# Four attention maxima placed elsewhere in VectorE's program, one of them in the following turn

### Which function is being tuned?

```python
x = x + gnn0(layernorm(x), adj, ...)     # ahead of the main loop
x = x + ffn0(layernorm(x), ..., edges)   # graph attention over 524288 edges gates 4 experts
x = x + gnn1(layernorm(x), adj, ...)     # below, then a feed-forward part
x = x + ffn1(layernorm(x), ...)          # a shared expert and a router to 2 of 8 experts

# gnn1: 8 heads of 16
scores = einsum("bhqd,bhkd->bhqk", q * scale, k)
scores = where(allowed[:, None], scores, -inf)
attn = softmax(scores, axis=-1)          # maximum, exponential, sum
ctx = einsum("bhqk,bhkd->bhqd", attn, v)
```

### What does the change do?

Block 0's maximum moves behind the normalisation sums of F, block 1's ahead of the Newton steps, and block 2's behind the last edge groups of the turn. Block 3's maximum and exponentials move into the next turn, behind its first edge group. ScalarE's exponentials of blocks 1 and 2 are moved to match. No operation is added or left out.

```diff
 # ScalarE
-                def exp(q):
-                    act.wait_ge(VD.sem, VD.at(d, f"max{q}"))
+                def exp(q, c=d):
+                    act.wait_ge(VD.sem, VD.at(c, f"max{q}"))
...
                 if E:
+                    exp(3, e)
                     probs_T(AE2, e, "PT3a", TE2, pT)
...
                     probs_T(AD, d, "PT0b", TD, pT)
+                    exp(1)
                 if F:
                     act.wait_ge(VF.sem, VF.at(f_, "norm3"))
...
-                if D:
-                    exp(1)
                 first_group(3)
...
+                other_groups(3)
                 if D:
                     exp(2)
-                other_groups(3)
-                if D:
                     probs_T(AD, d, "PT2a", TD, pT)
                     probs_T(AD, d, "PT2b", TD, pT)
-                    exp(3)
 # VectorE
-                def greatest(q):
-                    vec.wait_ge(TD.sem, TD.at(d, f"sc{q}"))
-                    sig(VD, d, f"max{q}", vec.tensor_reduce(nmax[:, q, :], pS[:, :, :], AX, ALU.max, negate=True))
+                def greatest(q, c=d):
+                    vec.wait_ge(TD.sem, TD.at(c, f"sc{q}"))
+                    sig(VD, c, f"max{q}", vec.tensor_reduce(nmax[:, q, :], pS[:, :, :], AX, ALU.max, negate=True))
...
                 first_group(0)
+                if E:
+                    greatest(3, e)
                 if D:
                     vec.wait_ge(TG.sem, TG.at(bounds[0], "sums_of_last"))
...
                 first_group(2)
-                if D:
-                    greatest(0)
                 if F:
                     vec.wait_ge(AF.sem, AF.at(f_, "n2"))
...
                     moments(cF, lambda q: at_block(f_, q), mv_two[:, 0:Q, :])
+                if D:
+                    greatest(0)
                 if H:
                     vec.wait_ge(TH.sem, TH.at(h, "down"))
...
+                if D:
+                    greatest(1)
                 if E or F:
                     newton(cN, mv_two[:, :, 1], nb_two[:, 0, :], nb_two[:, 1, :], nb_two[:, 2, :], nbi_two[:, :], rs_two[:, :])
...
-                if D:
-                    greatest(1)
                 first_group(3)
                 if D:
                     context(VD, cD, d, 0, TD)
-                    greatest(2)
                 other_groups(3)
                 if D:
+                    greatest(2)
                     context(VD, cD, d, 1, TD)
...
-                if D:
-                    greatest(3)
                 if F:
                     vec.wait_ge(TF.sem, TF.at(f_, "router"))
```

### What did one profiled run look like?

One profiled execution on the slowest core, in us unless ns is written; L12 is line 12 of the kernel. 1 busy time (PEld: TensorE's weight loads), 2 busy tenths in 40 slices (PEclk: granted clock), 3 DMA queues, 4 the chain that ended last, 5 costly groups with the idle time before them and its releaser, 6 DMA issues.

```text
span 5561.7 us, 110311 instructions
## 1 busy us (share of the span) xinstructions
PE 4239.6 (76%) x26354; PEld 2997.3 (54%) x26418; DVE 3556.5 (64%) x9822; ACT 2184.4 (39%) x4483; POOL 2699.4 (49%) x2719
## 2 busy tenths in 40 slices
PE   1777777777337888888888888888888887159993
PEld 1555555555225566656566565656656565137772
DVE  8898878887546767676766767676676764102223
ACT  1555555554202344334333433434343344024441
POOL 0000000000277777777667566766676637755552
PEclk8888878888656777777777777777777777579997
DMA  3010000010533333333333333333333322244447
GB/s 114 31 36 31 31 35 29 31 36 27 98 59 64 69 65 71 62 70 63 62 64 63 68 61 69 62 67 61 63 68 63 68 53 82 80 123 140 139 140 229
DMA packets 461605, 395.62 MB, mean 71 GB/s; under 512 B 136734, under 2 KB 361838, under 8 KB 460542
## 3 DMA queue, kind: packets, MB, share of 16 engines
q1 hardware_dynamic: 236478, 183.37, 11.3%
q0 software_dynamic: 86656, 68.38, 11.2%
q10 hardware_dynamic: 137920, 137.36, 8.7%
HBM read 259.90 MB, written 96.50 MB: 64 GB/s over the span
## 4 chain that ended last, share of the span: by engine, by line
PE 38%; DVE 29%; issue 15%; POOL 7%; ACT 5%; DVEq 4%; DMA 2%; ACTq 1%; SPq 0%; POOLq 0%
PE p L1363 5%; PE pS L1167 4%; DVE spare L1404 4%; POOL columns L653 4%; PE pS L1009 3%; POOL xslot L668 3%; PE psG L1356 2%; PE pS L1356 2%; PE p L1132 2%; PE p L1021 2%; DVE X L1845 2%; PE psG L1115 2%; PE p L1179 1%; PE p L985 1%; PE p L1174 1%
## 5 line engine op out<-in xcount | busy, mean ns | idle before, releaser
L653 POOL DMA_INDIRECT columns<-node_rows,spare x2048 | 2095.1, 1023 | 771.8 <-issue 767.8
L1404 DVE TENSOR_TENSOR spare<-spare 128x2048 f32<-128x2048 f32 (+1 forms) x442 | 748.9, 1745 | 33.7 <-ACT spare L703 27.1
L617 POOL PARTITION_ALL_REDUCE gmall<-gmx x1 | 2.3, 2312 | 1395.8 <-DVE gmx L1591 1395.8
L1115 PE MATMUL psG<-dm,words 128*128 x6939 | 326.9, 170 | 178.4 <-DVE words L1695 107.0
L1132 PE MATMUL p<-spare,Og 128*128 x2304 | 378.4, 212 | 63.7 <-DVE spare L1767 34.4
L1115 PEld LDWEIGHTS psG<-dm,words 128*128 (+1 forms) x6939 | 290.1, 100 | 246.1 <-issue 221.5
L679 POOL DMA_INDIRECT yrows<-big,small x288 | 282.8, 982 | 270.5 <-DVE sm L1948 198.2
L695 ACT ACTIVATE spare<-p 128x512 f32<-128x512 f32 x256 | 153.0, 598 | 663.3 <-PE p L1174 629.5
L1179 PE MATMUL p<-vext,spare 128*128 128x17 f32 x2048 | 348.2, 317 | 75.3 <-DVE bufC L1791 42.3
L1179 PEld LDWEIGHTS p<-vext,spare 128*128 128x128 f32 x2048 | 341.7, 260 | 106.0 <-issue 105.4
L1690 DVE SCALAR_TENSOR_TENSOR Og<-ring_dst,pair_base,iota_rel 128x1152 bf16 x256 | 363.6, 1420 | 14.0 <-issue 14.0
(11 more groups left out here) (441 smaller groups left out, 8742.4 us busy)
## 6 DMA issues: line engine op xcount, KB each, us to landing
spare<-dst_line ACTq DMA_DIRECT2D x259, 288.0 KB
spare<-in_m_W SPq DMA_DIRECT2D x148, 256.0 KB, 2.9
expert_rows<-yb SPq DMA_DIRECT2D x32, 1024.0 KB, 4.3
columns<-node_rows,spare POOLq DMA_INDIRECT x2048
yb<-expert_rows ACTq DMA_DIRECT2D x32, 1024.0 KB
ring<-columns SPq DMA_DIRECT2D x256, 126.0 KB
columns<-xslot SPq DMA_DIRECT2D x74, 264.0 KB, 3.3
spare<-yrows SPq DMA_DIRECT2D x32, 512.0 KB, 8.8
```

What stands on the lines that cost most here:

```text
L653: pool.indirect_dma_start(out=columns[:, k, :], out_offset=None, in_=node_rows, in_offset=bass.IndirectOffsetOnAxis(ap=gidx[:, k:k + 1], a ...
L1115: m = pe.matmul(d8[:, bass.ds(g % 2, 1), k * 8:(k + 1) * 8].rearrange("p o f -> p (o f)"), OT[:, bass.ds(g % 2, 1), k * P:(k + 1) * P].rea ...
L1404: m = vec.tensor_tensor(y[o], x[0], x[1], op)
```

### How fast was the old version?

| what | value |
| --- | --- |
| time, median of 3 (lowest to highest) | 5562.12 us (5562.02 to 5573.74) |
| profiled execution: time, span | 5563.39 us, 5561.7 us |
| TensorE, VectorE, ScalarE busy | 4239.6 (76%), 3556.5 (64%), 2184.4 us (39%) |
| chain that ended last: TensorE, VectorE, issue | 38%, 29%, 15% |
| maxima, 128 instructions | 1225 ns each, 250.8 us idle before them |
| exponentials, 1024 instructions | 383 ns each |

### What was predicted before the run?

VectorE (router to normalisation) and TensorE (scores to router) were taken to lead each turn by halves. +1.2 - 0.3 = +0.9 us a turn, 29 us over 32 turns, taken as 24: 5586 us, range 5548 to 5622.

### Did it help?

Change in run time: +1.2%.

The changed kernel took 5631.37 us (5630.74 to 5639.55) where the kernel before took 5562.12 us: a ratio of 1.0122, with a 95% interval of 1.0098 to 1.0146. It is 69 us slower, about 2.2 us in each of 32 turns.

A forecast was written before the change was run, and what follows sets the result against it.

The forecast's parts named there:

- The head: Start of the turn, behind the first edge group: block 3's maximum costs its whole 1.22 us there, +1.2 us a turn.
- The tail: End of the turn: estimated gain of 1.1 us in one turn, loss of 0.4 us in the next, about 0.3 us gained.
- The gain of block 1: Block 1's maximum, ahead of the Newton steps, starts about 3 us sooner; the 2.57 us stall before its transposes goes.
- TensorE's later wait for block 3: Block 3's exponentials end 3 us after TensorE began their transposes; TensorE's later waits for VectorE absorb that.
- The largest of the waits: Case for faster (0.20): VectorE's 213.2 us of score waits become finished edge groups, the whole 54.4 us stall goes, 5527 us.

### Why was the prediction wrong?

The forecast was 24 us slower; the kernel became 69 us slower. The direction was right and the size was not. The main cause is at the end of the turn, in ScalarE's step that asks for the destination list of the turn's last edge group, from which VectorE makes the group's one-hot columns. The change left that step behind the normalisation of F, while it brought forward both the group on VectorE that needs the list and the transposes on TensorE whose copy stands behind the step. With that one step moved ahead of the normalisation and all four maxima left where the change put them, the ratio to the kernel before fell from 1.0122 to 1.0022: it carries about 55 of the 69 us, with an uncertainty of 14. An early list was not tried in the kernel before; what it would gain there by itself is not known.

- **The head, forecast at 1.2 us a turn more: right in size.** From the router's maximum to the sums of the edges VectorE took 7.79 us before and 9.01 us after, 39 us in 32 turns, because block 3's maximum (1.22 us) stands in a run of instructions without gaps, and nothing was won where it left: the router that VectorE needs next ended there anyway. With block 3 put back, 31 us of the 69 came back in the changed kernel, and about 29 us with the list early (1.0022 to 0.9970).
- **That this holds in any surroundings: not so.** Moving block 3 alone in the kernel before lengthened the head by 1.16 us as well, but cost only 0.11% (6.6 us). The rest came back at the end of the turn, which became 0.57 us shorter. In one turn TensorE had full speed (1.00) 13 us after VectorE's addition of the attention result, where the kernel before had half of it (0.50). That the clock is what shortened the tail is not shown, nor what raised it.
- **The tail, forecast at 0.3 us a turn less: this is the step that failed.** From the shared expert's slots to the next router's maximum a turn became 1.26 us longer (45.22 instead of 43.96), 40 us in 32 turns instead of 10 us gained. The forecast let the last edge group run in its 3.9 us wherever it stood, with no price for a late list. Its own sum for one turn put block 2's transposes 0.7 us later than before (3127.1 instead of 3126.40), a loss; the gain of 0.3 us was an estimate that no row gave. Before, that group began 6.5 to 8.0 us after the list had been asked for, because block 2's maximum held VectorE back; in the changed kernel it began 1.7 to 2.5 us after, and its one-hot columns waited for the list in every turn, 1.0 to 2.4 us, 44.6 us over 26 turns. The list itself also came later: block 1's maximum now stands ahead of the Newton steps, so the normalisation that ScalarE does ahead of the request starts later, and the request went out 10.2 to 10.9 us after the addition of the attention result instead of 9.2 to 9.7.
- **The same step also holds back TensorE, and the forecast had no term for it.** TensorE can't write block 1's second four heads until ScalarE has copied the first four out. In the kernel before that copy began 0.04 us after the transposes ended, in each of 24 turns; in the changed kernel 1.4 to 4.5 us after (median 2.9), because the request, which had run beside block 1's exponentials, now stands bare ahead of the copy; with the list early 0.04 to 2.1 us after (median 0.4). In the same turns the 27 small matmuls of the last edge group took a median of 25 ns from start to start before and with the list early, and 60 ns in the changed kernel. With block 2 alone put back the wait for the list was gone (2.8 us in 26 turns), the copy was still late, and about 30 us came back; but that also moves block 2's maximum, so how the 55 us divide between the list and the copy stays open.
- **The gain of block 1: no gain while the request is late.** The stall of 1.1 to 2.6 us before block 1's transposes went away in every kernel with the earlier maximum. With blocks 2 and 3 put back but the list late, the tail was 0.87 us longer than before and the kernel 0.27% slower. VectorE hardly waited for the list at the last group there (4.1 us in 26 turns), but the copy behind the request began 11.8 us after the addition of the attention result instead of 11.0, so the earlier transposes bought nothing. That the late copy is the cause is argued from these times. With the list early the tail was 43.54 us, 0.42 us below that of before, where the forecast had 0.3; that this agreement is block 1's doing is not shown, since neither an early list alone nor block 1 alone with it was tried.
- **TensorE's later wait for block 3, expected to be absorbed: it was.** The transposes waited 1.8 to 2.5 us for the late exponentials, and the middle of the turn, from the sums of the edges to the shared expert's slots, did not grow (45.26 to 44.85 us).
- **The largest of the waits, VectorE's 213 us for scores:** it fell to 4.2 us and was worth nothing by itself. VectorE waits 160 us for the router and 67 us for the shared expert's matmuls instead, and in the fastest kernel of all it still waits 135 us for scores. Here the engine that stopped waiting at one place waited for the same leader at the next.

With the load early and block 3 back in its own turn, so that blocks 0, 1 and 2 stay moved, the kernel took 0.9970 of the time of the kernel before (0.9957 to 0.9982).

### What carries over to other kernels?

Work moved forward on an engine needs its inputs forward too: before an instruction is put at an earlier place, look up who asks for each of its operands, in which program and behind what, and move that request with it. Look as well at what a request ran beside: here it cost ScalarE nothing while exponentials were running, and held up the next copy once they had been moved away. A wait on the engine that is reordered may have been hiding a load; the profile shows no wait for that load until the reorder lets the engine come early. And a long total of idle time before an instruction is no measure of a gain: cut the turn at fixed instructions, and ask in each piece which engine leads.

### What did the runs show of the hardware?

TensorE's rate for small matmuls fell without the clock. The 27 small matmuls of an edge group, each recorded at 166 ns, took 0.82 us in the kernel with the early list, that is (820 - 166) / 26 = 25 ns from start to start, and 1.73 us, 60 ns, in the changed kernel, both at a granted clock of 1.00. The lower clock is not needed for a slow pass nor does it force so slow a one: in the kernel before such a set of 27 took 1.09 us at 0.50.

```profile
3046.30 1.09 PE L1115 MATMUL psG<-dm,words 128*128 x27
...
3046.20:3047.40 1.20, 1.20 (x30) 1.08 (x27) 1.03 (x5) 0.94 (x3) 0.90 (x2) 0.50 0.30 17
```

What goes with the slow pass is idle time of TensorE just before it. The traces of the eight kernels have 1077 whole sets of 27 at a granted clock above 0.98 between 2200 and 4800 us. In 236 of them TensorE had been idle before the first matmul, and every one of these ran at 60 to 68 ns. Of the 841 that followed other matmuls without a gap, 434 ran below 30 ns, the rest at up to 65. Traffic of the DMA engines does not separate them. The first set below, in the kernel with the early list, is slow at a DMA share of 0.00; the second, in the kernel before, is fast at 0.82 (the last three numbers of a stretch are the granted clock, the DMA share and GB/s):

```profile
2684.74 1.76 PE L1113 MATMUL psG<-dm,words 128*128 x27 [0.78 <-DVE words L1693]
...
2684.74:2686.50 1.76, 1.76 (x27) 1.40 (x27) 1.64 (x3) 0.00 (x0) 0.00 (x0) 1.00 0.00 0
```

```profile
3316.49 0.82 PE L1115 MATMUL psG<-dm,words 128*128 x27
...
3316.49:3317.31 0.82, 0.82 (x30) 0.73 (x27) 0.52 (x1) 0.82 (x3) 0.52 (x2) 1.00 0.82 46
```

The Trainium skill, "TensorE: Matmul & The Clock Gate", in its section "Wait — 56ns, not 53.3ns?", says that start to start never drops below about 25 ns however small the matmul is. The kernel with the early list agrees, with its 25 ns; the 60 ns at full clock are above that floor, and the rows show an idle TensorE before them, not why it then runs slower.
